# Other slots for the routing's scatter blocks, exponentials, places and choices in the shared expert's stage

**Profile.** The page is one execution under the profiler, slowest core; times in us unless marked ns, Lnnn a source line. Parts: engine busy times, 40 slices in busy tenths (PEclk is TensorE's granted clock), DMA queues, the critical chain, the costliest instruction groups (busy, mean ns, idle before and its releaser), DMA issues.

```text
span 627.5 us, 16905 instructions
## 1 busy us (share of the span) xinstructions
PE 595.6 (95%) x5107; PEld 486.1 (77%) x5107; DVE 506.1 (81%) x1209; ACT 385.3 (61%) x660; POOL 408.3 (65%) x319
## 2 busy tenths in 40 slices
PE   5889899999989999999999999999999999999992
PEld 3656566666656678888888888888888899889981
DVE  4888969889877985898989898989896667778880
ACT  3486737766866764767676767676754435555550
POOL 3462786887887421486868686858688566666663
PEclk8899999999999999999999999999999999999997
DMA  8887576594244954666667556676634364443411
GB/s 288 288 203 174 121 217 184 145 233 116 61 131 133 327 137 163 148 111 157 119 126 139 134 127 128 130 135 129 95 58 68 53 68 67 67 60 47 61 19 17
DMA packets 116740, 81.31 MB, mean 130 GB/s; under 512 B 71090, under 2 KB 106162, under 8 KB 116658
## 3 DMA queue, kind: packets, MB, share of 16 engines
q1 hardware_dynamic: 100802, 60.64, 39.5%
q0 software_dynamic: 13296, 16.92, 15.3%
q10 hardware_dynamic: 2560, 2.69, 1.3%
HBM read 43.21 MB, written 24.42 MB: 108 GB/s over the span
## 4 chain that ended last, share of the span: by engine, by line
PE 67%; POOL 9%; DVE 8%; issue 7%; ACT 4%; DMA 3%; SPq 0%; POOLq 0%; ACTq 0%
PE H L1443 30%; PE Y L1464 29%; PE Y L1361 5%; POOL xs_rows L503 4%; PE H L1346 3%; POOL wreg L481 2%; POOL wreg L471 2%; DVE hl L1120 1%; POOL wreg L485 1%; ACT hf L650 1%; DMA wreg<-in_vecs 1%; DMA xs_rows<-wreg 1%; POOL wreg L476 1%; ACT hh L658 1%; DVE wreg L881 1%
## 5 line engine op out<-in xcount | busy, mean ns | idle before, releaser
L719 ACT ACTIVATE hf<-H,prme 128x256 f32<-128x256 f32 (+1 forms) x312 | 149.3, 543 | 98.2 <-issue 87.4
L1443 PE MATMUL H<-xT,wreg 128*128 128x256 f16 (+1 forms) x1872 | 193.9, 263 | 0.0
L1464 PE MATMUL Y<-wreg,hh 128*128 x1136 | 188.3, 273 | 0.2
L1443 PEld LDWEIGHTS H<-xT,wreg 128*128 x1872 | 169.3, 98 | 17.7
L1464 PE MATMUL Y<-wreg,hl 128*128 x568 | 155.0, 273 | 0.0
L1464 PEld LDWEIGHTS Y<-wreg,hh 128*128 128x128 f16 x1136 | 111.1, 98 | 14.3 <-issue 0.6
L1203 DVE SCALAR_TENSOR_TENSOR hl<-hf,prme,hh 128x512 f16<-128x512 f32 (+1 forms) x156 | 115.3, 739 | 5.5
L1201 DVE TENSOR_SCALAR hh<-hf,prme 128x512 f16<-128x512 f32 (+1 forms) x156 | 87.8, 563 | 33.5 <-ACT hf L719 31.4
L553 POOL DMA_INDIRECT out_y<-hl,xgm x38 | 69.6, 1832 | 64.4 <-DVE hl L1229 44.9
L542 POOL TENSOR_SCALAR b2w<-b2t,wsel 128x256 f32<-128x256 f32 x71 | 98.7, 1605 | 17.6 <-DVE wsel L1218 12.1
L1346 PE MATMUL H<-xT,wreg 128*128 128x512 f16 x384 | 90.6, 385 | 6.7 <-ACT hf L650 4.9
(11 more groups left out here) (209 smaller groups left out, 679.1 us busy)
## 6 DMA issues: line engine op xcount, KB each, us to landing
stage<-in_w SPq DMA_DIRECT2D x16, 1024.0 KB, 6.3
b2t<-in_b SPq DMA_DIRECT2D x39, 128.0 KB, 3.2
wreg<-in_wpack SPq DMA_DIRECT2D x16, 256.5 KB, 3.8
wreg<-in_xt SPq DMA_DIRECT2D x16, 256.0 KB, 5.0
wreg<-in_vecs SPq DMA_DIRECT2D x16, 256.0 KB, 4.4
out_y<-wreg SPq DMA_DIRECT2D x16, 256.0 KB, 3.1
wreg<-in_x SPq DMA_DIRECT2D x14, 256.0 KB, 4.1
xs_rows<-wreg SPq DMA_DIRECT2D x9, 260.0 KB, 5.7
```

What stands on the lines that cost most here:

```text
L719: act.activation(hf[:, c, half * w:(half + 1) * w], H[c][:, half * w:(half + 1) * w], ACT.Gelu_apprx_tanh, bias=pr[:, ch:ch + 1], scale=pr ...
L1443: m = pe.matmul(H[c][:, half * w:(half + 1) * w], we[:, bass.ds(e + h * 2048 + k * 1024 + col, P)], xp[:, a + k, 0:w], start=i == 0, stop= ...
L1464: m = pe.matmul(Y[n % 2][:, j * D:(j + 1) * D], hx[:, n % 2, c * w + j * P:c * w + (j + 1) * P], we[:, bass.ds(e + 4096 + h * 2048 + c * D ...
```

**Timings so far.**

- median of 3 runs (lowest, highest): 634.6 us (633.39, 636.38)
- the profiled execution's own time, its span: 629.53 us, 627.5 us
- busy: PE, DVE, POOL, ACT: 595.6, 506.1, 408.3, 385.3 us
- chain that ended last: PE, POOL, DVE, issue, ACT, DMA: 67%, 9%, 8%, 7%, 4%, 3%
- PE busy in 25 us from 50, 75, 100, 125, 150, 175, 200 us: 22.73, 23.08, 24.73, 25.00, 23.44, 21.50, 25.00 us
- POOL busy in the same stretches: 12.45, 18.12, 20.84, 21.26, 20.50, 20.65, 11.13 us
- POOL L503, the indirect writes of rows: 64, 70.1 us, 1096 ns each
- ACT and PE from 300 to 627 us: busy 188.19 and 315.18 us

**Reference program.**

```python
z = relu(x @ Wd[id] + bd[id]);  y = x + z @ Wu[id] + bu[id]
n = (y - mean(y)) * rsqrt(var(y) + 1e-5) * g[id] + b[id]
probs = softmax(n @ gate_w + gate_b)            # 8 experts
val, idx = top_k(probs, 2);  val = val / (sum(val) + 1e-9)
h = gelu(einsum('bsd,edi->bsei', n, ew1) + eb1)
moe = sum_e weight[e] * (h[e] @ ew2[e] + eb2[e])
out = x + n + mlp(n, sh_w1, sh_b1, sh_w2, sh_b2) + moe
```

**Change tried.** Scatter blocks of a pair get slots from a function of their own; ScalarE does a pair's exponentials ahead of another pair's high halves; VectorE does the places at the head of a slot and pair 0's place and weights a slot earlier (slot 4), the choice of pair 1 at the head of slot 6, and the gate's halves after two statistics of the prelude. No operation is added or removed.

```diff
-SPREAD = {NP - 2: 49, NP - 1: 56}
+SPREAD = {NP - 2: 50, NP - 1: 56}
+def block_slot(p, i):
+    if p < PT or p == NP - 3:
+        return 12 + min(i, 2)
+    return 11 + i if p < NP - 2 else 10 + (p < NP - 1) + i // 2
@@ gpsimd_program
                     for i in range(4):
-                        if s == base(p) + (11 + (p < PT) + i if p < NP - 2 else 10 + i // 2):
+                        if s == base(p) + block_slot(p, i):
                             scatter(p, i)
@@ scalar_program
+                for p in then(s, 8):
+                    if p:
+                        exps(p)
                 for p in at(s, 5):
                     if p >= PT:
                         high_rows(p)
-                for p in then(s, 8):
-                    if p:
-                        exps(p)
                 for p in at(s, 4):
                     norm(p)
@@ vector_program
             low_turned(1)
-            gate_halves()
             statistics(2)
             variances(1, statistics(3))
+            gate_halves()
             for s in range(NS):
-                if s == 5:
+                if s == 4:
                     place(0)
+                    weigh(0)
+                for p in then(s, 10):
+                    if p:
+                        place(p)
+                if s == 6:
+                    choose(1)
                 for p in at(s, 2):
                     statistics(2 * p)
...
                 for p in then(s, 10):
                     if p:
-                        place(p)
-                    weigh(p)
+                        weigh(p)
                 for p in then(s, 8):
-                    if p:
+                    if p >= PT:
                         choose(p)
```

**Effect.** Change in run time: -0.4%.

| | before | after |
|---|---|---|
| median of 17 runs (lowest, highest) | 634.6 us (633.01, 636.4) | 632.26 us (631.11, 635.11) |
| ratio, 95% interval | | 0.996 [0.9948, 0.9971] |
| the profiled execution's own time, its span | 629.53 us, 627.5 us | 632.65 us, 630.7 us |

The kernel became 2.3 us faster, a third of the 6.7 us forecast.

The account below looks back on a forecast made before the run. The prediction took PE to bound the stage, stalling for helper engines' places in program order; 2 + 1.2 + 3.5 = 6.7 us should take 634.6 to about 628 us, 8 times in 10 between 623.5 and 633 us.

Parts of the forecast that it names:

- pair 7's stalls: Pair 7: pair 5's first block moves behind the row adds, exponentials fill ScalarE's wait; stalls of 1.80 and 1.70 us go.
- should reach the end: Shared stage's slots: the routed experts behind them keep PE 96% busy, so what the slots save should reach the end.
- nothing is added and so no term is paid back: Whole change: nothing is added, so none of the terms summing to 6.7 us is paid back in work.
- five stalls of TensorE: PE's five longest stalls in the slots, 1.91, 1.86, 1.17, 1.80 and 1.70 us, 8.4 us together; each is touched.
- the first two: PE's waits for pair 1's choice (1.91 us) and for the GELU behind pair 3's high halves (1.86): 2 us together, not 3.8.
- the logits' wait: PE's logits wait 1.17 us for a place; it goes, as places now head the slot; counted as 1.2 us.
- The other side: Delayed pair 2 roots and norm, late variances and held GELUs put four 2 us stalls on PE: about 636 us; slower 0.07.

Follow-up runs that it names:

- early half of the change alone: The change, but pairs 5 and 6 keep their blocks' slots, `SPREAD` stays 49, exponentials stay behind the high halves; 634.68 us against 634.62 before, ratio 1.0004.
- late half alone: Kernel before, plus only the change's block slots for pairs 5 and 6, `SPREAD` 50 and exponentials ahead of the high halves; 634.9 us against 634.62, ratio 1.0002.

**Why it came out at 2.3 us and not at 6.7.**

**The main cause.** The forecast added up TensorE's stalls, but in the shared expert's stage the pace is set by a chain of waits through GpSimd, VectorE and ScalarE, and much of what was taken from TensorE's stalls came back as other stalls. In traces of two executions of usual length (634.27 us before, 631.53 after) the kernel after loses 2.7 us of its lead between slots 17 and 21 (of 32, counted from 0), at two new stalls of 1.31 and 1.54 us; with the 3.73 us that pair 7's stalls give in slot 24 it is 6.07 us ahead at slot 25. In slots 25 and 26 it loses 5.09 us (they take 17.55 us instead of 12.46): TensorE's reports reach ScalarE and VectorE late there, TensorE stops in the middle of its products, and a stretch runs at half clock. Slot 28 gives back 1.95 us, and 2.93 us reach the routed experts; the spans differ by 2.6 us, the medians by 2.3. Another trace of the kernel after (632.65 us) has the losses in the same places with other sizes: 3.2 us between slots 17 and 21, a lead of 3.42 us at slot 25, 1.3 us lost in slots 25 and 26, where the clock stays up, and 1.67 us at the routed experts. So the 6.07 us, near the forecast's 6.7, are in part luck of the pair of traces: 1.7 us of the lead at slot 11 are a half-clock stretch in the trace of before, and the other execution of the kernel after has one too.

The table goes by the first pair.

| stretch of slots | gain (+) or loss (-) of the change, us | what the trace shows |
|---|---|---|
| up to slot 11 | +4.44 | 1.1 in slot 2, 1.1 at pair 1's rank, 0.6 at the GELU of slot 10 and 1.7 of half clock behind it |
| 11 to 17 | +0.47 | no stall over half a us in either trace |
| 17 | -1.37 | pair 4's rank waits 1.31 for its choice |
| 18 to 21 | -1.36 | a second product waits 1.54 for its low half |
| 21 to 24 | +0.16 | |
| 24 | +3.73 | pair 7's two stalls are gone |
| 25, 26 | -5.09 | late reports, breaks, half clock |
| 27, 28 | +1.95 | the two stalls in slot 28, 0.80 and 1.78 before, are one of 0.81 |

**The step that failed** is the sentence that the slots' savings "should reach the end", with its partner that nothing is added and so no term is paid back. It took five stalls of TensorE as terms that add up (2 us for the first two, 1.2 for the logits' wait, 3.5 for pair 7's two), because TensorE is the busiest engine. Of these, the first 3.2 us came to a lead of 2.2 us at slot 21 in one trace and to 0.5 us behind in the other, and the 3.5 us of pair 7 came in full (3.7) and were paid back in slots 25 and 26. But the chain of waits of the kernel before does not run through TensorE between 124 and 189.69 us. A few of its pieces:

```profile
141.54 2.49 POOL wreg L485 x2
...
160.38 1.27 POOL wreg L481
...
165.67 1.46 ACT hf L650 x2
...
179.15 2.52 POOL wreg L481 x2
...
189.69 2.36 PE Y L1361 x20
```

In that chain GpSimd, VectorE and ScalarE follow each other, and TensorE comes back in only at 189.69 us. A TensorE that arrives earlier waits longer for them. So 2.7 us of the early lead were waited out in two stalls that are in no trace of before at that size (1.31 and 1.54 us; 0 and 0.18 in the second trace of before): counted from slot 0, TensorE came to slot 17 4.91 us sooner than before, and the choice of pair 4 that it waits for there ended 1.9 us sooner; in the other trace of the kernel after TensorE came 2.75 us sooner and the choice ended 0.75 us later.

That the helpers pace this stage is shown twice. The two traces of the kernel before are 1.63 us apart at slot 11 and level at slot 21, so what TensorE had lost was made up. And with GpSimd's residual adds on 1 column of 256 and every engine's order as before the kernel took 626.02 us against 634.92, with slot 21 4.2 us sooner. How much of that is GpSimd's shorter queue and how much VectorE running undisturbed beside it was not separated.

With the early half of the change that slack is gone: in the five traces of kernels that have it, slot 21 starts at 136.54 and 136.64 us where no half-clock stretch fell ahead of it in the slots, and at 139.18 to 141.01 where one did, against 138.62 to 139.62 in four traces without the early half and with full adds. That fits an early half that gains 2 us in some executions and loses up to 2.3 in others, and its 634.68 us by itself.

**Point by point.**

- *The wait for pair 1's choice (1.91 us) and a GELU in slot 10 (1.86 us) give 2 us together.* The second stall stayed, as the forecast said it would (1.86 us, 2.44 before), and the first gave about 1.1 net, because TensorE then waited 1.40 us for a DMA. To that came 1.1 us in slot 2, not seen ahead: the first trace of before has a stall of 1.21 us there, longer than the logits' 1.17, which the forecast left out of its five longest. The rest of the 4.4 us is 0.6 at that GELU and 1.7 of half clock, which the second trace of before has behind its 2.44 us of idleness. The early lead of 4.4 us came to 2.2 at slot 21, behind the two new stalls. With the early half of the change alone the kernel took 634.68 us against 634.62.
- *The logits' wait, 1.17 us.* Worth nothing at slot 21: the second trace of the unchanged kernel does not have it, and slot 21 starts at 138.72 us in both. It comes and goes (1.31 us with the late half alone), and a row of one execution was taken for a property of the kernel.
- *Pair 7, 3.5 us.* Right in mechanism and size for slot 24: ScalarE's 5.06 us wait for row adds is gone, and the slot takes 5.69 us instead of 9.42, a gain of 3.73. What it left out is where the moved writes went: slots 25 and 26 take 13.8 to 17.6 us in the four traces with the change's slots for pairs 5 and 6, and 10.8 to 12.5 in the five with the slots of before. With the late half alone slot 24 gained 3.25 us, slots 25 and 26 lost 3.7, and the kernel took 634.9 us against 634.62.
- *The other side: four new stalls of 2 us each.* Two new stalls of about 1.5 us came up, at pair 4 and not where it was feared, and by another way.

**What the two new stalls are.** Pair 4's choice has an operation with two inputs in SBUF, which takes 0.21 to 0.23 us for most other pairs; here it took 3.15 us, from 138.59 us, while GpSimd ran an indirect write and then, from 139.16, two residual adds of 2.49 us together. It ended within 0.1 us of the adds (141.74 and 141.65). The kernel before has the same 3.17 us at 139.99, but there TensorE came later and did not feel it; with the adds on 1 column, which were over before it began, it took 0.23 us. The Trainium skill, page "SBUF — State Buffer", section "SBUF: two separate sides", says that VectorE and GpSimd share a pair of ports that one of them locks for a whole instruction, and that a VectorE operation with two SBUF inputs is such a claimant against a GpSimd operation that reads SBUF. This case agrees, by the 0.23 and 3.15 us and the common end. The operation's record begins 0.57 us ahead of the adds, beside the indirect write; what held it first the rows do not show.

**Where the later loss begins.** In the kernel after, the gate's logits of pair 7 are recorded on TensorE from 185.78 to 186.33 us, and the VectorE operation that reads them is released at 189.57; the GELU behind them waited 7.18 us for a signal that the profile gives no engine, and the next 3.52 us. The product that this GELU reads has its recorded end at 187.65, 4.8 us ahead of the GELU's start; where ScalarE sits waiting in the first trace of before, the distance is 0.04 us. The sort's first step stands in VectorE's order behind the low half that needs these GELUs. From the record of the expert counts on TensorE (192.49) to that first step (199.98) 7.5 us pass; in the second trace of before 3.8 us (198.66 to 202.43), in the first trace of before and with the adds on 1 column 0.8. Slot 29 starts 15.2 us behind the sort's first step in both traces of each kernel, and with the adds on 1 column too (16.8 to 19.0 in three of the kernels with other edits). So the end of the shared stage follows the sort, and the sort starts 2.93 us sooner than before, counted from slot 0, instead of 6. The Trainium skill, page "Perfetto Trace Analysis", section "Tensor Engine Instruction (MATMUL, LD_WEIGHTS)", says that the end which the profiler reports for a matmul is estimated, and that the semaphore is pushed only when PSUM has acknowledged the data. The rows agree that the record alone does not tell when the others may go on; that the distance can be 3 us and more is this case's number. Whether the products themselves ended late or only their reports came late, the rows do not tell.

**What stays open.** What holds TensorE's reports was not found. Moving pair 6's row writes later made slots 25 and 26 short (11.36 us) and slot 28 long (11.14 us), with the time at 632.46 us, so the loss moves with the writes in that one trace; the late report does not leave slot 25 with them, as a GELU still waited 5.83 us there. In each of the eight traces that have late reports at slot 25 a held GELU started 0.7 to 1.8 us behind the end of a run of GpSimd's row writes (in that trace at 195.17, the run ending at 194.05). That would fit a hold that lasts while the writes follow each other, but GpSimd waits for TensorE's reports there itself, and the first trace of before and the one with the adds on 1 column have the writes and no hold. Two kernels that fetch the first routed weights without waiting for the sort took 630.3 us (the change) and 634.22 (before), and slot 28's wait was there in both, so the fetch is not the cause. That neither half of the change gains alone while both together gain 2.3 us fits leads too small to outlast the hold; that is argued, and no run shows it.

**What to carry to other kernels.**

Before the stalls of the busiest engine are added up, look at whether the chain of waits runs through that engine in that stretch: where it runs through the helpers, a stall removed early can come back as another stall later, and cutting a helper's work was worth more here (8.9 us) than changing the order (2.3 us). Take a term from a stall only if a second execution of the same kernel shows it, and check that the profiled execution's own time lies among the timed runs. Ask of each gain which serial step comes next, here the sort, and what stands in front of it in its engine's order.

**What the runs showed of the hardware that was not expected.**

- A report of TensorE can reach the other engines late, counted from the recorded end: a VectorE operation was released 3.2 us after the recorded end of the matmuls it reads (186.33 to 189.57 us), a GELU waited 8.61 us in the kernel before and 7.18 us after. Two executions out of ten traced had nothing of it in slots 25 and 26 (the first of before and the one with the adds on 1 column), and these two are the shortest of their kernels (629.53 and 623.28 us).
- Short idleness can cost a second time. Behind pauses in the middle of products (0.93, 1.18 and 0.35 us) the granted clock stood at 0.50, that is 1.2 GHz, from 195 to 200 us, and 8 matmuls took 3.59 us where 12 take 2.75 at 2.4 GHz. Behind a pause of 2.44 us six took 2.71 instead of 1.47; behind pauses of 1.76, 2.48 and 2.69 us (the last two with one half of the change alone) six took 1.47, so the length of the pause does not decide it.
- One small VectorE operation grew from 0.22 to 3.15 us beside GpSimd's adds; with those adds on 1 column, and over before it began, it took 0.23.
